# The first group's shifted queries moved ahead, the last group cut in halves of queries, statistics in two pairs

## The chip, the cores and the metric

The kernel runs on all eight cores of one Trainium2 chip. Each core works alone on one half (128 tokens) of one of four sequences; the two cores of a sequence both compute keys and values for all 256 tokens. The time is that of the slowest core on the device, in microseconds. Engines are TensorE (PE), VectorE (DVE), ScalarE (ACT), GpSimd (POOL) and the DMA queues, of which SyncE (SP) issues most.

## The reference

A decoder layer of three parts on x of 4 x 256 x 256, each behind a layer norm and added to x. Only the first is touched:

```
q, k, v = x @ Wq (16 heads of 32), x @ Wk, x @ Wv (4 groups of 32)
q1,q2 = halves of q; k1,k2 = halves of k; rope on all
a1, a2 = softmax(q1 k1^T / 4 + causal), softmax(q2 k2^T / 4 + causal)
out = (a1 - lam * a2) @ v
mean, var of out over tokens and the 32 dims of each head
out = (out - mean) * rsqrt(var + 1e-5) * gn_w + gn_b, times 0.8, @ Wo
```

The other two are a gated product with a context matrix chosen by token id (4 contexts) and a mixture of 8 experts (top 2) with a shared expert.

## The kernel before, in words

Four groups (g = 0 to 3) of four heads share a key head. Tokens are two tiles of 128: t for queries, s for keys; l = 0, 1 counts the two softmaxes. For each group the work goes in these steps, each a function of its own name on each engine:

- `later_high` (ScalarE, L540) and `later_low` (VectorE, L787) split the rotated queries into a high and a low part, `queries` transposes them on TensorE (L1151, four matmuls with an identity, L1146), and a copy takes them from PSUM to `qt`: the first tile on ScalarE (L556), the second on VectorE (L816).
- `scores` (L1159) computes query-major scores in six uses of a ring of three PSUM banks, `maxima` (VectorE, L827) reduces each use to negative row maxima.
- `shift` (GpSimd, L415) writes these maxima into the stacked queries: for t = 0 behind the second maximum, for t = 1 behind the sixth. `shifted` transposes again on TensorE (L1155) and ScalarE copies (L570).
- `scores_t` (L1177) computes the scores key-major, with the maximum taken off by the extra rows, and ScalarE takes their exponential (`exps`, L581) into `probs`. `past` (GpSimd, L448) zeroes what lies in the future, but for the last group, where a mask product does it (L1186).
- `summed` (L1217, L1220) sums the exponentials with ones, `valued` (L1197, L1200) multiplies with v; `outputs` is both. VectorE's `invert` (L833, L835, L837) makes reciprocals and `normalise` (L846) the product; the halves of the two softmaxes are added on GpSimd for the first two groups (`attended`) and on VectorE for the last two (`add_halves`, L851).
- `group_stats` and `group_aggr` (L860, L865) give mean and variance by partition. `group_mean` and `group_var` on TensorE and `group_means`, `group_vars` on VectorE bring them together over the partitions of a head, GpSimd takes the power -1/2 (L487), `centred` (L886) and y follow, and four projections with Wo (L1332) add up in one PSUM bank, on which the next norm (L974) works. `HALVES` says which groups' statistics go together: groups 0 to 2, then group 3.

Each engine works through its own queue in the order written out by hand, and semaphores join them. A second ring of three PSUM banks, numbered by `ring_use` and `query_use`, holds all transposed queries and key-major scores in turn; a use waits until the third one before it has been read (`taken`). TensorE's order is at L1253 to L1334: in the loop of group g stand its shifted queries, the scores of group g + 1, the outputs of group g - 1 and the queries of group g + 2. `warm` (L1097) multiplies a constant to keep TensorE occupied while it would wait. ScalarE and GpSimd also split expert weights into high and low parts (`high_piece`, L587, and `low`, L307) in between, in a fixed order. `row_sums` (L855) sums the rows of x, Wo and the contexts for the following norms' means.

## Time and profile before

| | us |
|---|---|
| median of the runs | 95.24 (95.18 to 97.65) |
| the profiled execution | 95.18 |
| its span, slowest core | 93.5 (cores 92.8 to 93.5) |
| TensorE busy | 84.5 (90%) |
| TensorE weight load busy | 60.9 (65%) |
| VectorE busy | 68.3 (73%) |
| ScalarE busy | 48.2 (52%) |
| GpSimd busy | 59.6 (64%) |

Busy time says how long an engine had work, not that the work was needed: filler products count as busy, and matmuls are pipelined, so that their durations overlap. The sequence of attention goes up to about 61 us, the context part to about 71, the experts to the end. The granted clock of TensorE is 1.000 on the profiled core.

### The profile page before, as it was taken

How to read it: one execution, taken by the hardware profiler on the slowest of the kernel's cores; microseconds unless marked ns; L12 is line 12 of the kernel's file. 1: busy time of each engine (PE TensorE's matmuls, PEld its weight loads, DVE VectorE, ACT ScalarE, POOL GpSimd, SP SyncE). 2: the span in 40 equal slices, each digit the busy share in tenths (PEclk: the TensorE clock that was granted, in tenths of full speed). 3: DMA queues.
4: the chain of work that ended last, by engine and by line, in shares of the span. 5: the costliest groups of instructions: out<-in, count | busy, mean ns of one | idle time of the engine just before them, and what ended most of it. 6: DMA issues, size and time to landing. Idle time of an engine off the chain costs nothing.

```text
span 93.5 us, 1753 instructions; the slowest of 8 cores (92.8 to 93.5 us)
## 1 busy us (share of the span) xinstructions
PE 84.5 (90%) x606; PEld 60.9 (65%) x606; DVE 68.3 (73%) x175; ACT 48.2 (52%) x99; POOL 59.6 (64%) x97
## 2 busy tenths in 40 slices
PE   3967889699779999999999999989899999999980
PEld 1447678467439567945464455749685769999960
DVE  5952896999988679969976999687734487755610
ACT  0512288124997889593865905542490752552400
POOL 5990596312999999699597474458993799800000
PEclk9999999999999999999999999999999999999999
DMA  0969999999998100000000000000000000000001
GB/s 19 209 198 267 319 342 312 321 321 330 316 340 250 37 0 0 0 7 0 4 7 0 0 0 0 0 0 7 0 0 0 0 0 4 0 7 0 0 0 56
DMA packets 5393, 8.58 MB, mean 92 GB/s; under 512 B 548, under 2 KB 4229, under 8 KB 5384
## 3 DMA queue, kind: packets, MB, share of 16 engines
q1 hardware_dynamic: 4808, 8.06, 27.9%
q10 hardware_dynamic: 576, 0.41, 2.0%
q8 instruction: 5, 0.08, 0.4%
q14 instruction: 4, 0.03, 0.1%
HBM read 8.33 MB, written 0.13 MB: 91 GB/s over the span
## 4 chain that ended last, share of the span: by engine, by line
PE 72%; DVE 9%; DMA 7%; ACT 6%; issue 1%; POOL 1%; ACTq 0%; DVEq 0%
PE bank L1146 8%; DMA w_pairs<-dram_w_pairs 7%; PE bank L1188 6%; PE bank L1390 6%; PE bank L1391 5%; PE bank L1217 4%; PE bank L1173 4%; PE bank L1342 4%; PE bank L1351 4%; PE bank L1119 3%; PE bank L1170 3%; PE bank L1197 3%; PE bank L1396 3%; PE bank L1097 3%; PE bank L1332 2%; PE bank L1220 2%
## 5 line engine op out<-in xcount | busy, mean ns | idle before, releaser
L827 DVE TENSOR_REDUCE nmax<-bank 128x2 f32<-128x512 f32 (+1 forms) x24 | 15.2, 680 | 1.5 <-PE bank L1173 1.5
L581 ACT ACTIVATE probs<-bank 128x512 f32<-128x512 f32 x24 | 13.0, 594 | 6.2 <-PE bank L1188 6.2
L307 POOL TENSOR_TENSOR gu_lo<-gu,gu_hi 128x704 fp32r<-128x704 f32 x8 | 13.3, 1686 | 0.5 <-DVE y L966 0.5
L1173 PE MATMUL bank<-kt,qt 128*128 128x256 f32 (+1 forms) x32 | 11.6, 425 | 0.0
L1188 PE MATMUL bank<-qt,kt 128*128 128x512 f32 x24 | 10.1, 456 | 1.0 <-ACT probs L581 0.5
L1097 PE MATMUL bank<-filler 128*128 128x512 bf16 x26 | 8.6, 456 | 1.5 <-DVE filler L731 1.5
L1146 PEld LDWEIGHTS bank<-ident_r,stack_q 128*128 128x128 f32 x64 | 8.5, 190 | 2.0 <-issue 0.6
L1146 PE MATMUL bank<-ident_r,stack_q 128*128 128x128 f32 x64 | 9.1, 275 | 0.3 <-DVE stack_q L780 0.2
L1170 PE MATMUL bank<-mask,ident_b 128*128 128x256 bf16 (+1 forms) x24 | 7.6, 317 | 0.7 <-DVE qt L816 0.7
L1119 PE MATMUL bank<-w_pairs,xt 128*128 128x256 f32 x24 | 6.3, 391 | 1.4 <-DMA w_pairs<-dram_w_pairs 1.4
L448 POOL TENSOR_SCALAR_AFFINE_SELECT probs<-probs 128x512 f32<-128x512 f32 x12 | 7.4, 640 | 0.0
L685 ACT ACTIVATE gate_t<-bank,half_b 128x176 f32<-128x176 f32 (+1 forms) x9 | 3.8, 426 | 6.0 <-PE bank L1396 5.8
L420 POOL TENSOR_SCALAR stack_q<-nmax 128x8 fp32r<-128x8 f32 x8 | 1.9, 242 | 7.5 <-DVE nmax L827 7.5
L1173 PEld LDWEIGHTS bank<-kt,qt 128*128 128x128 f32 x32 | 6.3, 197 | 0.3
L307 POOL TENSOR_TENSOR dn_lo<-dn,dn_hi 128x1024 fp32r<-128x1024 f32 (+1 forms) x3 | 6.5, 2197 | 0.0
L587 ACT ACTIVATE gu_hi<-gu 128x704 fp32r<-128x704 f32 x8 | 6.2, 790 | 0.0
L1188 PEld LDWEIGHTS bank<-qt,kt 128*128 128x128 f32 x24 | 4.3, 191 | 2.5 <-ACT probs L581 0.8
L570 ACT ACTIVATE qt<-bank 128x512 fp32r<-128x512 f32 x8 | 4.9, 607 | 1.6 <-PE bank L1146 1.6
L1097 PEld LDWEIGHTS bank<-filler 128*128 128x128 bf16 x26 | 2.8, 117 | 4.4 <-issue 2.0
L1390 PE MATMUL bank<-gu_hi,xnt 128*128 128x352 f32 x16 | 5.6, 347 | 0.0
L1119 PEld LDWEIGHTS bank<-w_pairs,xt 128*128 128x128 f32 x24 | 4.2, 190 | 2.1 <-DMA w_pairs<-dram_w_pairs 1.8
L1027 DVE SCALAR_TENSOR_TENSOR gate_a<-gate_t,bank 128x176 f32<-128x176 f32 (+1 forms) x9 | 3.2, 356 | 3.0 <-ACT gate_t L685 2.9
(196 smaller groups left out, 219.1 us busy)
## 6 DMA issues: line engine op xcount, KB each, us to landing
gu<-dram_gu SPq DMA_DIRECT2D x4, 704.0 KB, 14.0
dn<-dram_dn SPq DMA_DIRECT2D x1, 1664.0 KB, 18.6
ct<-dram_ctx SPq DMA_DIRECT2D x1, 1024.0 KB, 12.2
sgu<-dram_sgu SPq DMA_DIRECT2D x1, 712.0 KB, 11.1
w_pairs<-dram_w_pairs SPq DMA_DIRECT2D x2, 256.0 KB, 6.4
wo<-dram_wo SPq DMA_DIRECT2D x1, 512.0 KB, 10.0
xt<-dram_xt SPq DMA_DIRECT2D x1, 256.0 KB, 3.1
w_pairs<-dram_w_pairs ACTq DMA_DIRECT2D x1, 256.0 KB, 6.3
```

The source lines that it names most:

```text
L307: return engine.tensor_tensor(lo, w, hi.bitcast(F32), ALU.subtract)
L448: pool.affine_select(block, block, [[0, REP], [1, P]], ALU.is_ge, 0.0, base=0, channel_multiplier=-1).then_inc(a_kept, 1)
L581: act.activation(prob(g, s, t, l), ring_bank(k).rearrange("p (h s) -> p h s", h=REP), ACT.Exp, scale=DH ** -0.5).then_inc(a_taken, 1)
L587: act.activation(hi, w, ACT.Copy).then_inc(w_hi, 1)
L827: dve.tensor_reduce(out, score_bank(g, i).rearrange("p (m s) -> p m s", m=n), AX_X, ALU.max, negate=True).then_inc(a_max, 1)
L1097: pe.matmul(bank[:, b, :], filler[:, 0:P], filler[:, :], start=True, stop=True)
L1119: last = pe.matmul(dst, xt[:, c, t * P:(t + 1) * P], w_pairs[:, k, c, :], start=c == 0, stop=c == ND - 1)
L1146: last = pe.matmul(ring_bank(k)[:, h * P:(h + 1) * P], stack_q[:, t, REP * g + h, :, :, :].rearrange("p l v d -> p (l v d)"), ident_r[:, : ...
L1170: pe.matmul(diagonal, ident_b[:, :], mask[:, :].unsqueeze(1).to_broadcast([P, 2 * len(heads), P]), start=True, stop=False, skip_group_chec ...
L1173: last = pe.matmul(o[:, j, :, :], qt[:, REP * g + h, t * P:(t + 1) * P], kt[:, :, g, 0:n], start=False, stop=True, skip_group_check=True)
L1188: pe.matmul(o, kt[:, l, g, s * P:(s + 1) * P], qt[:, REP * g:REP * (g + 1), t * P:(t + 1) * P], start=not masked, stop=True, skip_group_ch ...
L1390: pe.matmul(o, lhs, rhs[0], start=start, stop=False, skip_group_check=True)
```

## The change

In the first group the shifted queries of the first tile come on TensorE between the fourth and the fifth use of its scores, its first key-major scores right behind the sixth, and the queries of the second group only then; `ring_use` and `query_use` are renumbered to match. ScalarE copies both tiles of the queries of groups 0 and 1. `later_low` of the third group's queries moves behind the second group's maxima, `later_high` behind the first group's second exponentials. The shared expert's high piece and the bias rows move on ScalarE behind the copy of the third group's queries, their low pieces on GpSimd likewise. The row sums of x and Wo move from the phase g = 3 to g = 1.

The last group is done in two halves of queries: 128 queries with sums in bank 2 and values in bank 0, then the other 128 in banks 6 and 7, each with reciprocals, product, sum and statistics of its own, joined by one aggregate. The statistics' pairs are groups 0, 1 and groups 2, 3. The first pair's mean and variance products stand inside the third group's outputs, centring of groups 0 and 1 between the halves, and filler products are fewer.

```diff
@@ -216,6 +218,9 @@
         S_RING, B_RING, SUM_BANK, O_BANK = (0, 1, 2), (3, 4, 5), 6, 7
         inv = bank[:, SUM_BANK, 0:2 * NU]
+        LAST_SUM_BANK, LAST_O_BANK = (2, SUM_BANK), (0, O_BANK)
+        last_inv = [bank[:, b, 2 * P:2 * P + NU] for b in LAST_SUM_BANK]
         MEAN_BANK, FIRST_BANK, PAIR_BANK, KT_BANK = 4, (5, 2), (None, 6, 7), (1, 2)
         DEV_BANK, G_BANK, WO_BANK, WARM_BANK = (0, 4), (1, 3), 0, 2
...
@@ -307,13 +314,13 @@
             return engine.tensor_tensor(lo, w, hi.bitcast(F32), ALU.subtract)
-        HALVES = (slice(0, NG - 1), slice(NG - 1, NG))
+        HALVES = (slice(0, NG // 2), slice(NG // 2, NG))
         ON_POOL = NG - 2
         def summed_halves(g):
-            return (a_ao, g + 1) if g < ON_POOL else (a_ao_last, g - ON_POOL + 1)
+            return (a_ao, g + 1) if g < ON_POOL else (a_ao_last, 1 if g == ON_POOL else 1 + NT)
...
@@ -466,26 +480,27 @@
                 if g == 0:
                     rotated(4)
                     half_routes()
-                for i in ((0,), (1,), (2,), ())[g]:
-                    low(i)
+                if 0 < g < NG - 1:
+                    low(g)
                 if 0 < g <= ON_POOL:
                     attended(g - 1)
                 if g + 1 < NG:
                     shift(g + 1, 1)
                     past(g, 2)
+                if g == NG - 1:
+                    deviations(0)
                 if g > 0:
                     own_tokens(g - 1)
-                if g > 1:
-                    low(g + 1)
+                if g == NG - 2:
+                    low(3)
+                    low(4)
                 if g == 0:
+                    low(0)
                     pool.wait_ge(b_bias_hi, 1)
                     pool.tensor_tensor(bias_rows[:, :], bias_rows[:, :].bitcast(F32), bias_in[:, 1, :], ALU.subtract
                                        ).then_inc(b_bias, 1)
...
@@ -592,33 +608,37 @@
             first_high(0, 1)
             keys(0)
             first_high(1, 1)
-            queries(0, query_use(0, 0))
+            queries(0, 0)
             keys(1)
+            queries(0, 1)
             act.wait_ge(lam_sum, 1)
             act.activation(lam[:, 2:4], lam[:, 0:2], ACT.Exp).then_inc(lam_exp, 1)
             values()
             later_high(2)
-            queries(1, query_use(1, 0))
             for g in range(NG):
                 shifted(g, 0)
                 exps(g, 0)
+                if g == 0:
+                    for t in range(NT):
+                        queries(1, t)
                 shifted(g, 1)
-                if g == 0:
-                    act.wait_ge(s_bias, 32)
-                    act.activation(bias_rows[:, :], bias_in[:, 0, :], ACT.Copy).then_inc(b_bias_hi, 1)
-                if g == 0:
-                    later_high(3)
-                    act.wait_ge(s_sgu, 16)
                 if g == 1:
                     later_high(4)
                     act.wait_ge(s_gu, 16 * (E2 // 2))
-                for i in (range(0, 1), range(1, 3), range(3, 5), range(0))[g]:
+                for i in (range(0), range(1, 3), range(3, 5), range(0))[g]:
                     high_piece(i)
                 exps(g, 1)
+                if g == 0:
+                    later_high(3)
                 exps(g, 2)
                 if g + 2 < NG:
-                    queries(g + 2, query_use(g + 2, 0))
+                    queries(g + 2, 0)
+                if g == 0:
+                    act.wait_ge(s_sgu, 16)
+                    high_piece(0)
+                    act.wait_ge(s_bias, 32)
+                    act.activation(bias_rows[:, :], bias_in[:, 0, :], ACT.Copy).then_inc(b_bias_hi, 1)
...
@@ -850,6 +870,38 @@
                 dve.wait_ge(a_pv_read, g + 1)
                 dve.tensor_tensor(ao[:, g, :], parts_n[:, 0, :], parts_n[:, 1, :], ALU.add).then_inc(a_ao_last, 1)
+            def invert_last(t):
+                dve.wait_ge(a_sum, NG + t)
+                mark(dve.transpose(last_t[:, t, :], bank[:, LAST_SUM_BANK[t], 0:2 * P]))
+                settle()
+                mark(dve.reciprocal(last_inv[t], last_t[:, t, 0:2 * P:VW]))
+                settle()
+                dve.transpose(last_inv_t[:, t, :].rearrange("p (b r) -> p b r", r=VW),
+                              last_inv[t].unsqueeze(2).to_broadcast([P, NU, VW])).then_inc(a_inv, 1)
+            def normalise_last(t):
+                dve.wait_ge(a_inv, NG + t)
+                dve.wait_ge(a_pv, NG + t)
+                dve.wait_ge(*summed_halves(NG - 2))
+                dve.tensor_tensor(parts_n[:, :, t * P:(t + 1) * P], bank[:, LAST_O_BANK[t], 0:2 * P].rearrange("p (l t) -> p l t", l=2),
+                                  last_inv_t[:, t, :].rearrange("p (l t) -> p l t", l=2), ALU.mult).then_inc(a_pv_read, 1)
+            def add_last(t):
+                cols = slice(t * P, (t + 1) * P)
+                dve.wait_ge(a_pv_read, NG + t)
+                dve.tensor_tensor(ao[:, NG - 1, cols], parts_n[:, 0, cols], parts_n[:, 1, cols], ALU.add).then_inc(a_ao_last, 1)
+            def last_stats(t):
+                dve.wait_ge(a_ao_last, 2 + t)
+                mark(dve.bn_stats(gstat_last[:, t, :], ao[:, NG - 1, t * P:(t + 1) * P]))
...
@@ -899,15 +948,13 @@
             keys(1)
             maxima(0, 0)
             maxima(0, 1)
-            queries(0)
             dve.wait_ge(lam_exp, 1)
             mark(dve.tensor_tensor(lam[:, 4:5], lam[:, 3:4], lam[:, 2:3], ALU.subtract))
+            maxima(0, 2)
+            maxima(0, 3)
             later_low(2)
             settle()
             dve.tensor_scalar(lam[:, 5:6], lam[:, 4:5], -LAMBDA_INIT, None, ALU.add).then_inc(lam_ready, 1)
-            maxima(0, 2)
-            maxima(0, 3)
-            queries(1)
             maxima(0, 4)
             maxima(0, 5)
             later_products(3)
@@ -917,20 +964,27 @@
                         maxima(g + 1, i)
                 if g == 0:
                     later_products(4)
-                if g < NG - 2:
-                    later_low(3 + g)
-                if g == NG - 1:
+                if g == 1:
+                    later_low(4)
+                if g == 1:
                     row_sums(s_own, x_own[:, :].unsqueeze(1), 0, 1)
                     row_sums(s_wo, wo, 1, 2)
                     row_sums(s_wo, wo, 3, 2, 2)
+                if g == NG - 1:
+                    group_means(0, HALVES[0])
                 if g > 0:
                     invert(g - 1)
+                    if g == NG - 1:
+                        group_vars(0, HALVES[0])
+                        invert_last(0)
                     normalise(g - 1)
                     if g - 1 >= ON_POOL:
                         add_halves(g - 1)
                 if g + 1 < NG:
                     for i in range(3, S_USES):
                         maxima(g + 1, i)
+                if g == 0:
+                    later_low(3)
                 if g + 2 < NG:
                     queries(g + 2)
                 if g > 0:
@@ -939,26 +993,27 @@
             last = NG - 1
-            invert(last)
-            group_means(0, HALVES[0])
-            normalise(last)
-            group_vars(0, HALVES[0])
-            add_halves(last)
-            group_stats(last)
-            group_aggr(last)
+            normalise_last(0)
+            add_last(0)
+            last_stats(0)
             settle()
             dve.wait_ge(gn_ready, 2)
-            dve.wait_ge(g_own, last)
+            dve.wait_ge(g_own, 2)
             centred(0)
             centred(1)
-            group_means(1, HALVES[1])
-            centred(2)
+            invert_last(1)
+            normalise_last(1)
+            add_last(1)
+            last_stats(1)
+            last_aggr()
             dve.wait_ge(g_half, 1)
             mark(dve.scalar_tensor_tensor(own[:, last, :], ao[:, last, P:], const[:, C_OWN1:C_OWN1 + 1],
                                           own_part[:, last, 0, :], ALU.mult, ALU.add))
+            group_means(1, HALVES[1])
             group_vars(1, HALVES[1])
             settle()
+            dve.wait_ge(g_own, last)
+            centred(2)
             centred(last)
...
@@ -1262,76 +1317,124 @@
             projection(1, 1).then_inc(a_proj, 1)
             keys(1)
             queries(0, 1)
-            pe.wait_ge(s_w3, 16)
-            projection(0, 2)
             pe.wait_ge(a_kt0, 1)
             pe.wait_ge(a_kt1, 1)
             scores(0, 0)
             scores(0, 1)
-            projection(1, 2).then_inc(a_proj, 1)
             pe.wait_ge(a_kt0, NT)
             pe.wait_ge(a_kt1, NT)
             scores(0, 2)
+            pe.wait_ge(s_w3, 16)
+            projection(0, 2)
             scores(0, 3)
-            queries(1, 0)
-            queries(1, 1)
+            shifted(0, 0)
             scores(0, 4)
+            projection(1, 2).then_inc(a_proj, 1)
             scores(0, 5)
...
+            for l in range(2):
+                scores_t(0, 0, l)
+            for t in range(NT):
+                queries(1, t)
+            shifted(0, 1)
+            scores(1, 0)
+            scores(1, 1)
+            scores_t(0, 1, 0)
+            scores(1, 2)
+            scores_t(0, 1, 1)
+            scores_t(0, 2, 0)
+            scores(1, 3)
+            scores_t(0, 2, 1)
+            scores(1, 4)
+            scores(1, 5)
+            for t in range(NT):
+                queries(2, t)
...
+            def last_summed(t):
+                if t == 0:
+                    pe.wait_ge(a_max, S_USES * NG)
+                    pe.wait_ge(*taken(ring_use(NG - 1, S_00 + 1)))
+                else:
+                    pe.wait_ge(a_inv, NG - 1)
+                    pe.wait_ge(*taken(ring_use(NG - 1, S_11 + 1)))
+                cols = slice(t * P, (t + 1) * P)
+                for s in range(t + 1):
+                    for h in range(REP):
+                        src = probs_0[:, (NG - 1) % 2, h, :, cols] if s == 0 else probs_1[:, (NG - 1) % 2, h, :, :]
+                        last = pe.matmul(bank[VW * h:VW * (h + 1), LAST_SUM_BANK[t], 0:2 * P].rearrange("p (l t) -> p l t", l=2),
+                                         ones[:, :], src, start=s == 0, stop=s == t, skip_group_check=True)
+                last.then_inc(a_sum, 1)
+            def last_valued(t):
+                if t == 1:
+                    pe.wait_ge(a_pv_read, NG - 1)
+                cols, weights = slice(t * P, (t + 1) * P), slice(VW * (NG - 1), VW * NG)
+                for s in range(t + 1):
+                    for l, x in enumerate((v, v_second)):
+                        for h in range(REP):
+                            src = probs_0[:, (NG - 1) % 2, h, l, cols] if s == 0 else probs_1[:, (NG - 1) % 2, h, l, :]
+                            last = pe.matmul(bank[VW * h:VW * (h + 1), LAST_O_BANK[t], l * P:(l + 1) * P], x[:, s, weights], src,
+                                             start=s == 0 and l == 0, stop=s == t, skip_group_check=True)
+                last.then_inc(a_pv, 1)
             shifted(NG - 1, 0)
             summed(NG - 2, 0)
             for l in range(2):
                 scores_t(NG - 1, 0, l)
             shifted(NG - 1, 1)
+            pe.wait_ge(gn_ready, 2)
+            pe.wait_ge(a_max, S_USES * NG)
+            group_mean(0, HALVES[0])
             summed(NG - 2, 1)
+            scores_t(NG - 1, 1, 0)
+            group_var(0, HALVES[0])
+            scores_t(NG - 1, 1, 1)
             valued(NG - 2, 0)
-            for l in range(2):
-                scores_t(NG - 1, 1, l)
             scores_t(NG - 1, 2, 0)
+            last_summed(0)
+            scores_t(NG - 1, 2, 1)
             valued(NG - 2, 1)
-            scores_t(NG - 1, 2, 1)
-            outputs(NG - 1)
-            pe.wait_ge(gn_ready, 2)
-            group_mean(0, HALVES[0])
-            warm(WARM_BANK, 2)
-            group_var(0, HALVES[0])
-            warm(WARM_BANK, 7)
-            group_mean(1, HALVES[1])
+            last_valued(0)
+            last_summed(1)
+            last_valued(1)
+            pe.wait_ge(a_pv_read, NG)
             pe.wait_ge(w_mean, 1)
             pe.matmul(bank[:, WO_BANK, 0:D + 1], ident[:, :], x_own[:, :], start=True, stop=False, skip_group_check=True)
-            warm(WARM_BANK, 1)
+            pe.wait_ge(a_inv, NG)
+            warm(WARM_BANK, 4)
+            group_mean(1, HALVES[1])
+            def projected(g):
+                pe.wait_ge(*(g_y, g + 1) if g < NG - 1 else (g_y_last, 1))
+                return pe.matmul(bank[:, WO_BANK, 0:D + 1], y[:, g, :], wo[:, g, :], start=False, stop=g == NG - 1,
+                                 skip_group_check=True)
+            pe.wait_ge(w_mean, 2)
+            projected(0)
             group_var(1, HALVES[1])
-            pe.wait_ge(w_mean, 2)
-            for g in range(NG):
-                pe.wait_ge(*(g_y, g + 1) if g < NG - 1 else (g_y_last, 1))
-                last = pe.matmul(bank[:, WO_BANK, 0:D + 1], y[:, g, :], wo[:, g, :], start=False, stop=g == NG - 1,
-                                 skip_group_check=True)
-            last.then_inc(g_wo, 1)
+            projected(1)
+            warm(WARM_BANK, 3)
+            projected(2)
+            projected(NG - 1).then_inc(g_wo, 1)
             def gates(h, cs, es=range(E1)):
```

## Rows read from the trace of the kernel before

**Rows 1.** The page's chain that ended last, shares of the span by engine.

```profile
...
PE 72%; DVE 9%; DMA 7%; ACT 6%; issue 1%; POOL 1%; ACTq 0%; DVEq 0%
```

**Rows 2.** Busy time of each engine by stretch (length, PE, PEld, DVE, ACT, POOL, clock, DMA).

```profile
...
15.00:28.00 13.00, 10.99 (x61) 7.50 (x60) 11.84 (x24) 7.91 (x18) 7.00 (x14) 1.00 0.99 322
28.00:53.30 25.30, 25.30 (x258) 15.92 (x261) 21.13 (x44) 19.06 (x38) 21.01 (x36) 1.00 0.10 29
53.30:61.00 7.70, 7.62 (x66) 4.82 (x59) 6.64 (x23) 3.01 (x6) 4.52 (x6) 1.00 0.00 0
```

**Rows 3.** Timeline of VectorE, first groups: start us, busy us, engine, line, operation.

```profile
...
26.09 1.09 DVE L780 SCALAR_TENSOR_TENSOR stack_q<-qk,rstd_a,stack_q 128x128 fp32r<-128x128 f32 x2 [0.41 <-ACT stack_q L532]
...
33.11 0.62 DVE L780 SCALAR_TENSOR_TENSOR stack_q<-qk,rstd_a,stack_q 128x128 fp32r<-128x128 f32 x2 [0.72 <-ACT stack_q L532]
...
36.05 1.87 DVE L827 TENSOR_REDUCE nmax<-bank 128x2 f32<-128x512 f32 x3
```

**Rows 4.** Instructions grouped by line and shape, VectorE's query copies.

```profile
...
L816 DVE CAST qt<-bank 128x512 fp32r<-128x512 f32 x4 | 2.7, 686 | 0.0
```

**Rows 5.** Timeline of TensorE, first groups.

```profile
...
27.84 1.59 PE L1146 MATMUL bank<-ident_r,stack_q 128*128 128x128 f32 x12
...
30.21 0.70 PE L1188 MATMUL bank<-qt,kt 128*128 128x512 f32 x2
...
39.32 0.56 PE L1146 MATMUL bank<-ident_r,stack_q 128*128 128x128 f32 x4
```

**Rows 6.** Timeline of ScalarE, first groups.

```profile
...
24.47 0.78 ACT L609 ACTIVATE bias_rows<-bias_in 3x704 fp32r<-3x704 f32 x1
...
25.96 0.78 ACT L587 ACTIVATE sgu_hi<-sgu 128x712 fp32r<-128x712 f32 x1
```

**Rows 7.** Timeline of GpSimd, shift of the third group.

```profile
...
38.34 0.21 POOL L422 TENSOR_TENSOR stack_q<-nmax,stack_q 128x8 fp32r<-128x8 f32 x1
```

**Rows 8.** Timeline of VectorE, last group.

```profile
...
46.84 1.27 DVE L855 TENSOR_REDUCE row_sum<-wo 128x2 f32<-128x512 f32 x2
...
51.34 0.69 DVE L846 TENSOR_TENSOR parts_n<-bank,inv_t 128x512 f32<-128x512 f32 x1 [0.86 <-PE bank L1200]
52.06 0.42 DVE L851 TENSOR_TENSOR ao<-parts_n 128x256 f32<-128x256 f32 x1
...
53.26 0.72 DVE L833 STREAM_TRANSPOSE sums_t<-bank 128x512 f32<-128x512 f32 x1
...
54.95 0.12 DVE L874 COPY gtmp<-bank 128x3 f32<-128x3 f32 x1
55.11 0.40 DVE L876 TENSOR_TENSOR gtmp<-gtmp 128x3 f32<-128x3 f32 x1
...
57.15 0.17 DVE L865 BATCH_NORM_AGGREGATE gmv<-gstat 128x2 f32<-128x6 f32 x1
57.23 0.57 DVE L886 TENSOR_SCALAR own<-own,gtmp,gn 128x128 f32<-128x128 f32 x2
...
60.92 0.49 DVE L974 TENSOR_SCALAR xc<-bank 128x256 f32<-128x256 f32 x1 [0.20 <-PE bank L1332]
```

**Rows 9.** Timeline of TensorE, last group.

```profile
...
50.57 0.43 PE L1200 MATMUL bank<-probs,v 128*32 128x128 f32 x8
...
51.14 0.39 PE L1186 MATMUL bank<-ident_b,mask 128*128 128x512 bf16 x1
...
52.58 0.61 PE L1220 MATMUL bank<-probs,ones 128*32 128x256 f32 x8
...
54.42 0.39 PE L1243 MATMUL bank<-gmv,centre 128*128 128x3 f32 x2
...
58.57 0.28 PE L1250 MATMUL bank<-gtmp,blk 128*128 128x1 f32 x2
58.71 2.17 PE L1332 MATMUL bank<-wo,y 128*128 128x257 f32 x8
```

**Rows 10.** Timeline of GpSimd, power over one group.

```profile
...
59.12 0.55 POOL L487 TENSOR_TENSOR gtmp<-gtmp,const 128x1 f32<-128x1 f32 x1 [1.80 <-DVE gtmp L880]
```

56 lines of the change are left out of this document (29 added, 27 removed).

## The prediction

> **What bounds the kernel now.** I read the chain of waits first: TensorE holds 72% of it and VectorE 9% [rows 1]. The busy time by stage then says where TensorE is the limit. From 28 to 53.3 us it works all 25.30 us, so whatever delays it there is paid in full; from 15 to 28 us it stands for 13.00 - 10.99 = 2.0 us, and from 53.3 to 61 us it looks full but is filled up with filler products [rows 2]. In that last stretch the chain of statistics sets the end, on VectorE: reciprocals at 53.26, the last group's aggregate at 57.15, its norm at 60.92 [rows 8]. The granted clock is 1.00 in all three. So the change aims at two places, 2.0 us of stops early and some 7 us of VectorE work late. What matters is whether VectorE's queue, 91% busy early (11.84 of 13.00), lets it through.
>
> **First group.** Removed from VectorE: two of its four query copies, about 0.6 us each from start to start (0.69 with the end) [rows 4]; ScalarE takes them while it waits. But the low halves for the third group's queries, which end at 26.09 + 1.09 = 27.2 today [rows 3], are now queued behind maxima 3 to 5 of the second group, where they stood ahead of them. Three maxima are 1.87 [rows 3]. Third-group queries can't be transposed before those halves, so today's end becomes 27.2 + 1.8 - 1.2 = 27.8 if VectorE idles as much as today. I keep its idle, since the new order makes the second group's scores wait for the first group's shift, transposes, exponentials and then the copy of the second group's queries, all in series. With a little off, because the first maxima now come straight behind the keys, the transposes start at 27.7, against 27.84 [rows 5]. TensorE stops for about 2.5 us ahead of them in one piece, in place of several short ones: the early gain is 0.1. Bounds: 26.5 if all 1.16 us of VectorE's idle goes, 28.2 if its new wait adds half a microsecond.
>
> **ScalarE behind it.** Between the copy of the third group's queries and that of the second group's shifted ones now stand the high part of the shared weights (0.78) and the bias rows (0.78), about 0.69 each from start to start; both were done earlier, at 25.96 and 24.47 [rows 6]. The first copy starts some 0.6 behind the transposes at 27.7 and takes 0.5, then 1.4, then the shifted copy 0.6: TensorE may go on with the transposed scores at 30.8. Today it does at 30.21 [rows 5]. Delay at this point: 0.6.
>
> **Row sums one phase earlier.** Two sums over wo of 1.27 and one half as wide, 0.3, together 1.5 [rows 8], move from the last group's phase to the second group's, behind the low halves at 33.11 and ahead of the reciprocals that stand ahead of maxima 3 to 5 of the third group, at 36.05 [rows 3]. These maxima release GpSimd's shift, done at 38.34 + 0.21 = 38.55 [rows 7], and that releases the transposes at 39.32 [rows 5]. Slack is 0.77, the sums take 1.5, so 0.73 comes out as a TensorE stop. Both add, as low halves and scores are each 0.6 late already: 1.3 at 39.3 us. VectorE recovers at the next reciprocals, where it idles today, but TensorE, which never idles before 53.3, gives nothing back. What the sums leave free in the last phase is a wait of VectorE anyway. Bounds for this step: 0 (its queue got early enough) to 1.5.
>
> **Last group.** I count this in the time of today's trace and add the 1.3 afterwards. Moved ahead of the third group's last value products on TensorE (50.57) are: mean of the first pair of groups, two pairs of products of 0.39 overlapped, 0.5 (like those at 54.42); its variance 0.1; the halved sum, 0.43 by estimate from the eight products of the same width at 52.58, 0.61 with their pipelined end; and one masked block, a mask product of 0.39 and the scores partly beside it, 0.46 by estimate [rows 9]. They start 1.5 later. VectorE's normalisation, now at 51.34, follows at 52.85 [rows 8]. The first half's reciprocals fit in VectorE's wait in front of it.
> From there to the last aggregate VectorE has today 57.15 - 51.34 = 5.8 us. It keeps the third group's work, 53.26 - 51.34 = 1.9. Then the halves. A 512-wide product takes 0.69 and a 256-wide sum 0.42 [rows 8], so a half's normalisation is 0.42 and its 128-wide sum and statistics 0.29 each: with the waits for its own results about 1.05. Two centrings, 0.57, now stand before the second half and stood behind it. The reciprocals of that half: all of them take 54.95 - 53.26 = 1.7 today, two transposes 0.27 shorter leave 1.15. Its normalisation, sum, statistics and the step to the aggregate 1.2. Sum 1.9 + 1.05 + 0.6 + 1.15 + 1.2 = 5.9. The aggregate starts at 58.75, that is 1.6 later: cutting in halves doubles fixed parts, and VectorE pays them.
> From the aggregate to the norm today 3.8 [rows 8]. Saved: the variance product stands at 58.57, 1.4 behind 57.15 and behind filler and the residual's product; now nothing but its input holds it, the mean product's 0.39 and two instructions of 0.12 and 0.40 like those at 54.95 and 55.11, some 1.0 with the steps between [rows 8, 9]: 0.4 saved. Added: the power over two groups, 0.55 for one today [rows 10], 0.2 more by estimate; and the third group's projection, which today is done before the last y, now waits for the same power and stands before the fourth: a quarter of the 2.17 for four [rows 9], 0.5. Net +0.3, and the norm is 1.9 late. Bounds: 1.0, if the third group's products are no later for VectorE than 0.6; 2.5, if the products between are resumed slowly.
>
> **Sum.** 0.6 + 0.7 + 1.9 = 3.2. Behind the norm no step is edited, and GpSimd's and ScalarE's pieces of the weights shift with the rest; I cost that at nothing, and at 0.3 where these pieces came late. The DMA queues issue as before. The profiled execution took 95.18 with a span of 93.5, and the median shown is 95.24, so both are one base: 95.2 + 3.2 = **98.4 us**, span 96.7. Taking the steps' bounds not all at one end, the forecast's own range is 97.1 to 99.7.
>
> **A rule against it.** TensorE's granted clock is 1.00 in every stretch above, with 2.0 us of idle spread over 13 [rows 2]. The change gathers about 2.5 us in one stop at 25 us, and a like one ahead of the last means, as four filler products stand there where nine do now.
> The Trainium skill, TensorE: Matmul & The Clock Gate, section HAM oscillation, says that such pauses between bursts can bring the array back to half rate; by it the sum would be that of the third rival below, and no stop of this length stands in this trace to try it.
>
> **Rivals.**
> 1. Not slower. It decides at one place, the low halves for the third group's queries. If VectorE is through its queue so early that those queries are transposed by 25.7 instead of 27.7, all of TensorE's 2.0 us of early stops are gone, and with them VectorE is early enough to hide row sums and the two ScalarE pieces: -2.0 + 1.9 gives 95.1. For it: 1.2 us of copies leave a queue that had 1.16 idle. Against: three maxima move in front of the halves, and they alone take those 1.2 back. Chance 0.13.
> 2. Late stage as bought. The halves overlap as meant, VectorE's wait of 0.9 before 51.34 is used and the aggregate comes no later; only the 1.3 of the middle is left: 96.5. Against it is the count of VectorE instructions. Chance 0.10.
> 3. The clock falls to the lower of its two levels, 1.2 GHz, in one of the two stops. Every microsecond of TensorE work done before it rises costs one more; that work is 2 us in the last projections [rows 9] and more behind the early stop: 2 to 3 on top, 100.9. Against: the trace keeps 1.00 over all its stops, each shorter. Chance 0.10.
> 4. The middle is hidden, by an early VectorE or by sums that find a wait, and only the last group's 1.9 comes: 97.1. Chance 0.12.
> The forecast keeps 0.55.
>
> **Numbers.** What can't be told from no change is within 2%, 93.3 to 97.1. Slower by more: 0.52 of the forecast, 0.10 of the third, half of the fourth, 0.68. Within: 0.03, most of the first, all of the second, half of the fourth, 0.25. Faster: 0.07, the first with more gained than costed. The range runs from 95.6, which leaves out most of the first rival, to 100.2, which leaves out the clock's case: these make up the 2 in 10.
>
> **What would show it.** Right, step by step: the third group's first query transposes stand near 27.7 behind an idle of over 2 us that VectorE's low halves end; ScalarE's shifted copy of the second group ends an idle of 0.5 to 0.8 near 30; the shift behind the third group's maxima ends another near 40; the last aggregate starts near 60 and the norm near 64. It would be wrong if TensorE is busy through 25 to 28 us, if the maxima of the third group start under 37 us, or if the norm follows less than 8 us behind the start of the third group's last value products, where today's 60.92 is 10.4 behind 50.57. A granted clock under 1.00 in a stretch would speak for the third rival.

## The result and the profile after

The changed kernel takes 102.28 us (median of 10, 101.08 to 104.79) where the kernel before takes 95.52 on the same chip. The ratio is 1.063, interval 1.060 to 1.066: slower by some 6.0 us, where 3.2 had been forecast. The ratio leaves out the slowest executions of either kernel (of the changed one, those in which some core's mean clock was 0.933 or less), which is why it is less than the ratio of the medians. The profiled execution took 102.01, with a span of 100.3.

The first view is the span and the mean granted clock of each core.

```profile
core 0: 97.9 us, clock 1.000
core 1: 100.2 us, clock 0.949
core 2: 98.9 us, clock 0.966
core 3: 99.3 us, clock 0.966
core 4: 97.8 us, clock 1.000
core 5: 97.6 us, clock 1.000
core 6: 99.1 us, clock 0.966
core 7: 100.3 us, clock 0.949
```

Two losses are on top of each other. The three cores that kept the full clock take 97.6 to 97.9, where before all eight take 92.8 to 93.5: the new order of the work costs about 4.5. The other five had a lower clock for a while and take 98.9 to 100.3. The windows of core 7 show where; the columns are length, busy time of PE, PEld, DVE, ACT and POOL with instructions, granted clock, DMA share and GB/s.

```profile
28.00:32.00 4.00, 3.66 (x21) 3.05 (x20) 2.08 (x3) 2.73 (x5) 3.18 (x4) 0.69 0.52 171
32.00:36.00 4.00, 4.00 (x24) 1.79 (x25) 2.38 (x6) 3.55 (x7) 3.57 (x6) 0.50 0.00 0
...
64.00:68.00 4.00, 4.00 (x13) 2.42 (x13) 2.03 (x7) 1.18 (x2) 2.38 (x2) 0.62 0.00 0
```

The clock of core 7 falls to its lower level behind each of the two long stops of TensorE, around 25 to 27.6 and around 60 to 62.7 us. The other four fall behind one of the two or both, and core 1 also once before, at 0.69 from 8 to 12 us. On core 4 all these windows are at 1.00, with stops as long (2.31 and 2.37). The timelines of TensorE on core 7 and core 4 show the first stop, and what eight equal products behind it take at either level.

```profile
27.62 1.56 PE L1201 MATMUL bank<-ident_r,stack_q 128*128 128x128 f32 x12 [2.31 <-DVE stack_q L800]
33.44 1.94 PE L1272 MATMUL bank<-probs,ones 128*32 128x512 f32 x8
```

```profile
27.27 1.56 PE L1201 MATMUL bank<-ident_r,stack_q 128*128 128x128 f32 x12 [2.31 <-DVE stack_q L800]
30.54 0.70 PE L1243 MATMUL bank<-qt,kt 128*128 128x512 f32 x2 [0.76 <-ACT qt L586]
31.93 1.07 PE L1272 MATMUL bank<-probs,ones 128*32 128x512 f32 x8
39.12 0.39 PE L1225 MATMUL bank<-mask,ident_b 128*128 128x512 bf16 x1 [0.78 <-DVE nmax L847]
40.90 0.50 PE L1243 MATMUL bank<-qt,kt 128*128 128x512 f32 x1 [0.32 <-DVE qt L836]
41.24 0.56 PE L1201 MATMUL bank<-ident_r,stack_q 128*128 128x128 f32 x4
54.39 0.43 PE L1255 MATMUL bank<-probs,v 128*32 128x128 f32 x8
61.35 0.38 PE L1298 MATMUL bank<-gmv,centre 128*128 128x2 f32 x2 [2.37 <-DVE gmv L903]
```

I read the cost of the order on core 4, since no clock disturbs it. Cores don't start together, so both kernels are set against one early instruction, the transposes of the first group's second tile: 14.44 on the profiled core before, 13.87 here. Core 4 of the changed kernel therefore counts 0.57 more. VectorE of core 4:

```profile
26.28 0.93 DVE L800 SCALAR_TENSOR_TENSOR stack_q<-qk,rstd_a,stack_q 128x128 fp32r<-128x128 f32 x2
33.44 1.10 DVE L800 SCALAR_TENSOR_TENSOR stack_q<-qk,rstd_a,stack_q 128x128 fp32r<-128x128 f32 x2 [0.71 <-ACT stack_q L547]
38.38 1.87 DVE L847 TENSOR_REDUCE nmax<-bank 128x2 f32<-128x512 f32 x3
40.17 0.68 DVE L836 CAST qt<-bank 128x512 fp32r<-128x512 f32 x1
61.09 0.20 DVE L903 BATCH_NORM_AGGREGATE gmv<-gstat_last 128x2 f32<-128x12 f32 x1
65.35 0.49 DVE L1029 TENSOR_SCALAR xc<-bank 128x256 f32<-128x256 f32 x1 [0.71 <-PE bank L1428]
```

| event, aligned | before | after | later by | forecast |
|---|---|---|---|---|
| third group's query transposes | 27.84 | 27.84 | 0.0 | -0.1 |
| transposed scores of the second group | 30.21 | 31.11 | 0.9 | 0.6 |
| third maximum and on of the third group (VectorE) | 36.05 | 38.95 | 2.9 | 2.1 |
| third group's shifted transposes | 39.32 | 41.81 | 2.5 | 1.3 |
| third group's last value products | 50.57 | 54.96 | 4.4 | 2.8 |
| last aggregate | 57.15 | 61.66 | 4.5 | 2.9 |
| norm | 60.92 | 65.92 | 5.0 | 3.2 |

The column before is [rows 3, 5, 8, 9]. The early transposes of core 4 happen to be 0.4 ahead of those of the same core before, 14.29 (core 4 of the other runs has them anywhere from 13.3 to 14.2), so its span grows by 4.5 where the work behind them is 5.0 late. From the norm to the end both kernels take 32.5, as forecast. What is left to settle is how the 2.5 of the middle and the 2.5 of the last group divide, and what the clock takes.

### The profile page after: what moved, and what is told of

The parts are those of the page before. It is cut to its first block, busy times and chain, and to the rows that moved or that the text cites. A ratio compares the mean times of both kernels' runs of the same rounds, so it can differ in the third digit from the quotient of the medians.

```text
span 100.3 us, 1806 instructions; the slowest of 8 cores (97.6 to 100.3 us)
## 1 busy us (share of the span) xinstructions
PE 88.1 (88%) x627; PEld 64.0 (64%) x627; DVE 68.0 (68%) x180; ACT 49.8 (50%) x101; POOL 59.3 (59%) x97
## 4 chain that ended last, share of the span: by engine, by line
PE 65%; DVE 18%; DMA 6%; ACT 4%; issue 2%; POOL 1%; ACTq 0%; DVEq 0%
PE bank L1201 6%; DMA w_pairs<-dram_w_pairs 6%; PE bank L1243 6%; PE bank L1493 5%; DVE nmax L847 5%; PE bank L1494 5%; PE bank L1272 4%; PE bank L1445 4%; PE bank L1454 4%; PE bank L1228 3%; PE bank L1174 3%; PE bank L1428 3%; PE bank L1252 3%; PE bank L1499 3%; PE bank L1225 2%
## 5 line engine op out<-in xcount | busy, mean ns | idle before, releaser
L597 ACT ACTIVATE probs<-bank 128x512 f32<-128x512 f32 x24 | 13.5, 597 | 10.3 <-PE bank L1243 10.2
L314 POOL TENSOR_TENSOR gu_lo<-gu,gu_hi 128x704 fp32r<-128x704 f32 x8 | 13.3, 1685 | 0.5 <-DVE y L1021 0.5
L1228 PE MATMUL bank<-kt,qt 128*128 128x256 f32 (+1 forms) x32 | 12.3, 449 | 0.0
L1201 PEld LDWEIGHTS bank<-ident_r,stack_q 128*128 128x128 f32 x64 | 9.1, 199 | 4.1 <-DVE stack_q L800 2.6
## 6 DMA issues: line engine op xcount, KB each, us to landing
ct<-dram_ctx SPq DMA_DIRECT2D x1, 1024.0 KB, 11.9
```

What stands on the lines that cost most here:

```text
L314: return engine.tensor_tensor(lo, w, hi.bitcast(F32), ALU.subtract)
L597: act.activation(prob(g, s, t, l), ring_bank(k).rearrange("p (h s) -> p h s", h=REP), ACT.Exp, scale=DH ** -0.5).then_inc(a_taken, 1)
L1201: last = pe.matmul(ring_bank(k)[:, h * P:(h + 1) * P], stack_q[:, t, REP * g + h, :, :, :].rearrange("p l v d -> p (l v d)"), ident_r[:, : ...
L1228: last = pe.matmul(o[:, j, :, :], qt[:, REP * g + h, t * P:(t + 1) * P], kt[:, :, g, 0:n], start=False, stop=True, skip_group_check=True)
```

## The experiments

Theory: all 5.0 is order of work, in four separable parts (ScalarE's two pieces, row sums, pairs, halves), and the clock takes the rest because TensorE stands over two microseconds twice. Rivals: one part carries it all, or the clock is a symptom without a price.

**Fillers in both stops.** The changed kernel, only with filler products where it stands.

```diff
+            pe.wait_ge(a_mul, NG - 1)
+            warm(O_BANK, 10)
             for t in range(NT): queries(2, t)
...
-            warm(WARM_BANK, 4)
+            warm(WARM_BANK, 14)
```

> The changed kernel with ten more filler products of TensorE (0.22 us each, 2.2 together) in each of its two long stops: ahead of the third group's query transposes, and ahead of the last pair's means. Theory A, the granted clock fell because TensorE stood still for 2.3 us in one piece: no core shows a clock under 1.00, all cores take the 97.6 to 97.9 us of the undisturbed ones, and the time is about 99.4 us, 1.9 less than the changed kernel's 101.3. Theory B, the clock falls for another reason (the die's load, or the new order of the products): cores under 1.00 remain, time 101 or more. The fillers could also be in the way of real work, if the stops end earlier than seen: then up to 0.5 slower than 99.4 with the clock at 1.00.

Measured: 101.06 (median of 4), ratio 1.054 (1.046 to 1.063), 1.7 above the time expected. In the profiled execution no core's clock fell behind the two stops any more, and seven cores kept 1.00, at 97.8 to 98.7. Core 1 fell all the same (99.5), but elsewhere, at 0.78 and 0.79 in the windows from 8 to 12 and 12 to 16, behind a wait of 1.20 for the first weights. So the fills do what they are for, and there is a third place. In three of the four executions some core was at 0.983 or less; the fourth, with none, took 100.12. Where the clock fell is seen in the profiled one alone.

**The first part alone, the second part alone.** One run undoes the halves and pairs, the other the new order of the first group with ScalarE's pieces and the row sums.

```diff
# first part alone
-        HALVES = (slice(0, NG // 2), slice(NG // 2, NG))
+        HALVES = (slice(0, NG - 1), slice(NG - 1, NG))
...
# second part alone
-                if g == 1:
+                if g == NG - 1:
                     row_sums(s_own, x_own[:, :].unsqueeze(1), 0, 1)
...
```

> The first part of the change alone (order of the first groups, ScalarE's two pieces, row sums in the second group's phase), the last group and the statistics as before. From the core whose clock stayed at 1.00 the first part cost 2.45 us at the shifted queries of the third group. Theory A: 93.3 + 2.45 gives 95.7 us on undisturbed cores, and cores whose clock falls behind the early stop take 1 to 2 more: time 97.7 undisturbed-only, 98.5 to 99.3 for the slowest core, no fall of the clock near 64 us. Rival, the prediction's own size of the first part (1.3): 96.5. Rival, TensorE's later work makes the loss good: under 96.

> The second part of the change alone (last group in halves, statistics in two pairs), the first groups, ScalarE's pieces and the row sums as before. By the core at full clock the part costs 2.5 us: 95.2 + 2.5 = 97.7, and 98.5 to 99 where the clock falls behind the stop ahead of the last means. The prediction had 1.9: 97.1. Rival, the row sums that this version keeps ahead of the reciprocals stand in the way of the new means: 0.5 more. No fall of the clock near 28 us by theory A, one there by theory B.

Measured: 100.2 (median of 4, 98.34 to 100.83) and 99.79 (median of 4, ratio 1.043, 1.034 to 1.053). Of the cores that kept the clock, at 0.998 or more, two take 95.3 with the first part and a third 96.4, its early transposes only at 15.00; with the second part one takes 96.1. From the early transposes to the end it is 93.5 - 14.44 = 79.1 before, 95.3 - 13.93 = 81.4 with the first part, 96.1 - 14.21 = 81.9 with the second and 97.8 - 13.87 = 83.9 with both: 2.3 and 2.8 more, together 5.1 where both together take 4.9. They add; neither hides behind the other. The clock falls behind the stop that each has, and not where the other's would be; besides, three cores of the two runs also had it below 0.70 from 8 to 12 us, among them core 5 of the first part, the slowest at 98.5. Windows of core 4 of the first part alone, then of core 3 of the second part alone:

```profile
28.00:32.00 4.00, 3.58 (x16) 2.96 (x15) 1.88 (x3) 2.97 (x6) 3.27 (x2) 0.58 0.34 101
...
60.00:68.00 8.00, 7.76 (x50) 5.98 (x51) 6.15 (x19) 3.48 (x8) 4.81 (x7) 1.00 0.01 2
```

```profile
28.00:36.00 8.00, 7.94 (x81) 5.48 (x81) 6.47 (x12) 6.60 (x13) 7.83 (x12) 1.00 0.30 80
60.00:64.00 4.00, 3.82 (x13) 2.71 (x14) 2.32 (x11) 0.91 (x2) 1.11 (x2) 0.58 0.01 4
```

**Row sums put back, then ScalarE's pieces too.** Both on top of the fillers.

```diff
-                if g == 1:
+                if g == NG - 1:
                     row_sums(s_own, x_own[:, :].unsqueeze(1), 0, 1)
...
# and in the second run: g = 0's two pieces ahead of the copy
-                if g + 2 < NG:
-                    queries(g + 2, 0)
                 if g == 0:
                     act.wait_ge(s_sgu, 16)
                     high_piece(0)
...
+                if g + 2 < NG:
+                    queries(g + 2, 0)
```

> The changed kernel with the fillers of e1_fills, and the row sums of x and Wo back in the last group's phase. The step of the row sums was put at 0.7 us. At full clock TensorE waited 0.78 us for the third group's fourth maximum and 0.32 for the fourth group's query copy, both behind the sums in VectorE's queue. If both waits come from the sums: 1.1 less than e1_fills, about 98.3. If the late low halves are enough to cause them: less than 0.4. If the sums then delay the last group: no gain.

> e4_fills_sums with ScalarE's two pieces (high part of the shared weights, bias rows) ahead of the copy of the third group's queries instead of behind it. TensorE's wait of 0.76 us for the shifted copy of the second group should go: undisturbed cores from 96.5 to 95.8 us. Rival, the copy behind the pieces is now itself late, or VectorE's chain takes the wait over at the next maxima: no change, 96.5.

Measured: 100.77 (median of 6, 98.69 to 101.98; ratio 1.036, 1.029 to 1.043) and 97.84 (median of 5; ratio 1.027, 1.025 to 1.029). The cores that kept the clock go from 97.8 to 98.7 down to 96.3 to 97.0, and to 94.8 to 96.1. TensorE's third-group shifted transposes on core 4 of each, with the early transposes they are set against, first the fillers alone, then row sums back, then the pieces too:

```profile
13.97 0.61 PE L1201 MATMUL bank<-ident_r,stack_q 128*128 128x128 f32 x4
41.33 0.56 PE L1201 MATMUL bank<-ident_r,stack_q 128*128 128x128 f32 x4
```

```profile
39.94 0.56 PE L1201 MATMUL bank<-ident_r,stack_q 128*128 128x128 f32 x4
37.07 1.88 DVE L847 TENSOR_REDUCE nmax<-bank 128x2 f32<-128x512 f32 x3
```

```profile
39.22 0.56 PE L1201 MATMUL bank<-ident_r,stack_q 128*128 128x128 f32 x4
36.35 1.87 DVE L847 TENSOR_REDUCE nmax<-bank 128x2 f32<-128x512 f32 x3
```

Less their early transposes (13.97, 14.07, 14.22) they stand at 27.36, 25.87 and 25.00, before at 39.32 - 14.44 = 24.88. Row sums cost 1.5, the pieces 0.9, and 0.1 is left: the middle is settled. The maxima give the reason. They are late by 2.9, 1.4 and 0.5, and TensorE by 2.5, 1.0 and 0.1. The slack between them is 0.4 each time, not the 0.77 of the forecast.

**Pairs without halves.** The second part alone, with the last group done whole, and six fillers in place of four.

```diff
-            last_summed(0)
...
-            last_valued(0)
-            last_summed(1)
-            last_valued(1)
+            outputs(NG - 1)
```

> e3_tail_only without the cut in halves: the last group whole as before, but the statistics in the pairs of the change, their first products inside the third group's outputs, the projections split as in the change. Theory C, halving doubles the fixed parts of VectorE's chain: of the 2.7 us that the tail cost undisturbed cores, 1.5 go, undisturbed cores at 94.4 us. Rival D, the place of the means' products and the late projection of the third group are the cost: only 0.5 goes, 95.4. Rival E, the pairs alone help: under 93.2.

Measured: 96.91 (median of 5), ratio 1.018 (1.015 to 1.020). VectorE on core 4 of this run, whose early transposes are at 14.11, then on core 7 of the second part alone, at 14.21; an aggregate and the norm each:

```profile
57.65 0.17 DVE L910 BATCH_NORM_AGGREGATE gmv<-gstat 128x2 f32<-128x6 f32 x1
62.31 0.49 DVE L1018 TENSOR_SCALAR xc<-bank 128x256 f32<-128x256 f32 x1 [0.71 <-PE bank L1403]
```

```profile
59.04 0.20 DVE L896 BATCH_NORM_AGGREGATE gmv<-gstat_last 128x2 f32<-128x12 f32 x1
63.30 0.49 DVE L1022 TENSOR_SCALAR xc<-bank 128x256 f32<-128x256 f32 x1 [0.71 <-PE bank L1411]
```

Against before (42.71 and 46.48 by the same count) pairs alone are late by 0.8 and 1.7, with the halves by 2.1 and 2.6. The halves cost 1.3 at the aggregate and give back 0.4 behind it, so 0.9 in all, where 1.5 had been expected; the pairs cost 0.8 ahead of it and 0.9 behind it.

**The first part as it might have been.** Low halves behind the second group's fourth maximum, the shared weights' high piece ahead of the third group's copy, bias rows later still, row sums and last group as before.

```diff
-                if g == 0:
-                    later_low(3)
...
                     for i in range(3, S_USES):
                         maxima(g + 1, i)
+                        if g == 0 and i == 3:
+                            later_low(3)
```

> The first part of the change with its three costs taken out, last group as before: low halves of the third group's queries on VectorE behind the second group's fourth maximum, not the sixth; the shared weights' high part on ScalarE ahead of the copy of those queries, the bias rows behind the shifted copy of the second group; row sums in the last phase. If VectorE's queue is what held the first part: query transposes at 26.4 instead of 27.7 us, undisturbed cores at 92.2 us against 93.2, time 94.2. Rival, the 1.2 us are given back at the next maxima of VectorE: 93.2 and no change of time.

Measured: 98.11 (median of 4, 96.5 to 98.71). Core 3, which kept the clock, takes 93.0, that is as before, but TensorE still stood 2.1 us at the same place, on most cores the clock fell behind it, and the slowest took 97.0. The low halves had been put 1.2 earlier and took 1.91 instead of 0.93: something else was in their way.

**Fillers at the start of the kernel before**, since in the fillers run a core had fallen there.

```diff
             last.then_inc(a_mean, 1)
+            warm(7, 4)
```

> The kernel before with four more filler products of TensorE behind the first means, where it waits for the first weights. In e4 the core that took 100.3 us had waited 2.37 us for these weights and had its clock at 0.62 and 0.52 in the two following stretches, core 0 waited 0.61 us and kept 1.00. Theory: disturbed runs of every version begin with that stop. With the fillers no core shows less than 1.00 near 10 us; undisturbed time the same 95.2, or 0.2 more where fillers stand in the way. Rival: clocks under 0.99 and times of 97 remain as often.

Measured: 95.27 (median of 10), all between 95.01 and 95.51; ratio 0.999 (0.996 to 1.002). The 13 executions of the kernel before beside it go from 94.96 to 97.75, five of them at 96.0 or more. The fillers change nothing of the usual time and, in these ten executions, take the late cores away.

**All three fillers in the changed kernel.**

> The changed kernel with filler matmuls in all three stretches in which TensorE stands for over a microsecond: four behind the first means, ten ahead of the third group's transposes, ten ahead of the last means. Theory (4.4 us are order of work, about 1.8 us are the clock): no core below 0.99, spans 97.6 to 98.4, time 99.6 to 99.9. Rival (the whole loss is order of work, the clock costs nothing): time 101.3 as before the fillers. Rival (fillers delay the matmuls behind them): spans over 98.8.

Measured: 100.46 (median of 4, 100.26 to 101.02), ratio 1.057 (1.052 to 1.062). In the profiled execution no core was below 1.00, spans 97.6 to 98.8; in the one of 101.02 four cores were at 0.971 to 0.980. The time is 0.5 above what I expected, so I had given the clock too much. With the clock held the loss is 5.4; without the fillers it is 6.0. The clock's own share is 0.6, and by the two intervals it may be 0.1 to 1.1. That is its share by the ratios. By the medians the changed kernel loses 102.28 - 95.52 = 6.8 and this run 100.46 - 95.17 = 5.3, 1.5 less. The fillers cost nothing of their own: from the early transposes to the end core 4 takes 97.8 - 13.81 = 84.0 here and 97.8 - 13.87 = 83.9 without them.

**The reordered first part with fillers; and with GpSimd out of the way.**

```diff
# second run: GpSimd's two pieces leave their place beside the low halves,
# and four fillers stand in the stop in place of eight
-                if g == 0:
-                    rotated(4)
-                    half_routes()
...
+                if g == 0:
+                    rotated(4)
+                if g == NG - 1:
+                    half_routes()
```

> The version with only the first part of the change and everything of it reordered (low halves behind the second group's fourth maximum, ScalarE's second piece ahead of the third group's copy, row sums in the last phase, last group as before), with fillers in its stop and at the start. Theory: no core below 0.99, spans 92.5 to 93.2, time 94.6 to 95.1, no more than 0.6 below the kernel before. Rival (the stop of 2.1 us still costs order): spans over 93.8, time over 95.6.

> The run above with two pieces of GpSimd's work (the rotation for the fifth piece and the halves of the routes) moved away from beside the low halves of the second group's shifted queries. Theory (VectorE's two-input operations are slow because GpSimd works beside them): the pair takes at most 1.2 us instead of 1.91, the third group's transposes start 0.7 to 1.0 earlier (about 26.2), spans 92.0 to 92.6, time 94.0 to 94.5. Rival (the pair is slow for another reason): the pair stays over 1.7 us and the time stays that of the run above.

Measured: 95.53 (median of 12), ratio 1.004 (1.002 to 1.006), spans 92.5 to 93.8; and 94.86 (median of 12), ratio 0.996 (0.993 to 0.999), spans 92.3 to 92.9. The first is 0.4 above the range I gave, the second 0.4 above its own, but what slowed the low halves shows clearly. VectorE and GpSimd on core 4 of the first of these runs, then VectorE and TensorE on core 4 of the second:

```profile
25.02 1.91 DVE L799 SCALAR_TENSOR_TENSOR stack_q<-qk,rstd_a,stack_q 128x128 fp32r<-128x128 f32 x2
25.01 0.73 POOL L419 TENSOR_TENSOR qk<-rope 128x256 f32<-128x256 f32 x1
25.70 1.09 POOL L412 TENSOR_TENSOR half_routed<-routed,const 128x512 f32<-128x512 f32 x1
```

```profile
25.35 0.60 DVE L800 SCALAR_TENSOR_TENSOR stack_q<-qk,rstd_a,stack_q 128x128 fp32r<-128x128 f32 x2
26.00 1.56 PE L1199 MATMUL bank<-ident_r,stack_q 128*128 128x128 f32 x12
38.23 0.50 PE L1241 MATMUL bank<-qt,kt 128*128 128x512 f32 x1 [0.33 <-DVE qt L836]
38.57 0.56 PE L1199 MATMUL bank<-ident_r,stack_q 128*128 128x128 f32 x4
```

And the next pair of low halves in the second run, with what GpSimd did beside it:

```profile
31.25 2.13 DVE L800 SCALAR_TENSOR_TENSOR stack_q<-qk,rstd_a,stack_q 128x128 fp32r<-128x128 f32 x2 [0.71 <-ACT stack_q L546]
31.29 1.68 POOL L499 TENSOR_TENSOR bias_rows<-bias_rows,bias_in 3x704 fp32r<-3x704 f32 x1
```

The same two instructions take 1.91 beside GpSimd's products and 0.60 without, and the transposes behind them start at 26.00 - 14.12 = 11.9 behind the early ones, where before it is 13.4. Of these 1.5 only 0.4 arrive at 38.57, where TensorE waits for VectorE's copy. The rest is lost on VectorE at the next pair: it starts 1.5 earlier than before (31.25 - 14.12 = 17.1 against 33.11 - 14.44 = 18.7), comes to lie beside GpSimd's bias rows, takes 2.13 in place of 0.62 and ends when it ended before, at 19.3. The move took the conflict away at one pair and put it at the next; no run took it away from both.

**GpSimd's move in the kernel before.** Is it the move alone that gains?

> The kernel before with two things of the run above and nothing else: fillers at the start and in front of the first means, and GpSimd's rotation for the fifth piece and halves of the routes behind the second mask of the first group and in its last phase. It tells whether the 0.3 to 0.4 us by which that run beats the kernel before are GpSimd's move or the first part of the change. Theory (the move alone buys it): the low halves that took 1.09 beside GpSimd take at most 0.7, and the third group's transposes, which waited for them, start up to 0.4 earlier; spans 92.4 to 93.2, time 94.7 to 95.0. Rival (in the old order the move buys nothing, since the third group's copies and exponentials set the pace): time 95.1 to 95.4, and the reordered first part is what brings the rest.

Measured: 95.81 (median of 12) beside 96.28 of before, ratio 1.001 (0.998 to 1.005). The low halves take 0.61 (the next pair 1.38, 0.61 on the same core before), yet TensorE's transposes don't come earlier: core 4 has them 26.84 - 13.43 = 13.4 behind the early ones, as before. In the old order ScalarE's exponentials hold TensorE just ahead of them:

```profile
26.27 0.50 PE L1190 MATMUL bank<-qt,kt 128*128 128x512 f32 x1 [0.50 <-ACT probs L582]
26.84 1.36 PE L1148 MATMUL bank<-ident_r,stack_q 128*128 128x128 f32 x10
```

So the gain of 0.4% needs both, the new order of the first group and a GpSimd that leaves VectorE alone at 25 us. The version of the run before this one is the quickest found here.

## Why the prediction was right or wrong

The direction was right and the time wrong: 98.4 with a range to 100.2 against 101.2 by the ratio (102.28 as median). Point by point:

- **First group: held.** Transposes 0.1 earlier were forecast, 0.0 came; a stop of about 2.5, it is 2.31 and VectorE's low halves end it, as written. Taking copies off VectorE bought nothing, because the maxima took their place.
- **ScalarE behind it: right mechanism, small.** 0.6 forecast, 0.9 at the transposed scores, behind a wait of 0.76 for ScalarE's copy. The run with the pieces moved gave 0.9 back.
- **Row sums: the step that failed.** "Slack is 0.77, the sums take 1.5, so 0.73 comes out as a TensorE stop." The slack was read from GpSimd's shift alone. But what stands behind these maxima on VectorE is its copy of the fourth group's queries, and TensorE's scores ahead of the transposes wait for that; they also wait for the maxima themselves, which free their banks. Both waits are in the rows above (0.78 for nmax, 0.32 for qt). By that path the slack is 0.4. And VectorE was later than thought, 2.9 and not 2.1: the low halves at 33.44 took 1.10 in place of 0.62 [rows 3], 0.5, and ScalarE's delay was 0.3 more. Together 2.9 - 0.4 = 2.5 in place of 1.3.
- **Last group: right mechanism, too small.** 2.5 in place of 1.9. TensorE's additions ahead of the value products cost 1.9 instead of 1.5, VectorE's distance to the aggregate grew by 0.1, as forecast (5.9 for 5.8), and from aggregate to norm 0.5 more, not 0.3. Halves cost more than they saved, as the count of fixed parts said.
- **Behind the norm: held**, 32.5 in both.
- **The clock, rival 3 with 0.10: the chance was the mistake.** It was priced at 2 to 3 on the core that falls; core 7 is 2.5 over core 4, 0.3 of it there already at the early transposes. The argument against it, that the trace kept 1.00 over all its shorter stops, said nothing of the longer ones, which the forecast itself counted. On the chip's time it is worth 0.6 by the ratios, 1.5 by the medians. The forecast took the Trainium skill, TensorE: Matmul & The Clock Gate, section HAM oscillation, as a rule against the change: pauses between bursts can bring the array back to half rate. The pauses told of there are waits for DMA, these are waits for VectorE. By that rule the time was to be the third rival's; the trace agrees on five of eight cores, at 0.50 in the worst window, and core 4 with the same stop shows that it is no certainty.
- **Rivals 1, 2 and 4 fell.** The queries were not early, the aggregate was 2.0 late by itself, and the middle cost more, not nothing.

Of the 2.8 between forecast and result, 1.2 is the middle, 0.6 the last group, 0.6 the clock. The remaining 0.4 is between one core and the slowest of eight, and stays unexplained.

The 0.5 by which the low halves at 33.44 were longer is GpSimd's work beside them again. The changed kernel itself shows it, by its cores: where a clock fall had made the pair late enough to miss GpSimd's mask, it was quick. Core 4, then core 2:

```profile
33.14 1.27 POOL L462 TENSOR_SCALAR_AFFINE_SELECT probs<-probs 128x512 f32<-128x512 f32 x2
```

```profile
33.69 1.22 POOL L462 TENSOR_SCALAR_AFFINE_SELECT probs<-probs 128x512 f32<-128x512 f32 x2
35.02 0.61 DVE L800 SCALAR_TENSOR_TENSOR stack_q<-qk,rstd_a,stack_q 128x128 fp32r<-128x128 f32 x2
```

On core 4 the pair at 33.44 stands beside the mask and takes 1.10; on core 2 the mask is over at 34.9 and the pair takes 0.61. Cores 3, 6 and 7, whose pairs start in between, take 0.72, 0.92 and 0.79.

What stays open: how much a given piece of GpSimd's work adds was not worked out; the bias rows stood beside a pair of 1.44 in one run, for its first 1.0, and beside one of 2.13 in another, for 1.7. What decides which cores fall in clock behind equal stops wasn't found.

## What to carry to other kernels

When work moves up on an in-order engine, read the slack from everything that the delayed instructions release, also the bank they free and the copy queued behind them; the nearest release decides. If a change gathers idle time of TensorE in one stop, put filler products there before judging the order, so that the clock doesn't blur it. And when two engines share work on the same data, look at what a pair of instructions takes at each place where it runs: a duration that varies threefold here came from the other engine's work beside it. Moving that work helps only as far as it doesn't land beside the next such pair.

## What the hardware showed that I had not expected

**Two-input products of VectorE beside GpSimd.** A pair of low halves took between 0.60 and 2.13 us with equal shapes: 0.60 with GpSimd idle or nearly so, 1.10 and 1.38 beside a mask, 1.91 beside two products, 2.13 beside the bias rows. The Trainium skill, SBUF — State Buffer, section Who interferes with whom, says that a VectorE instruction with two inputs in SBUF contends with a GpSimd instruction that reads SBUF. The trace agrees: 1.91 beside two GpSimd products, 0.60 with them moved; and 2.13 where the move had put the bias rows beside the next pair.

**A late first transfer can cost the clock.** With equal code, the fillers and row sums run had one core that waited longer for its first weights. A window of that core, 5:

```profile
8.00:12.00 4.00, 3.37 (x13) 3.08 (x14) 1.25 (x4) 0.00 (x0) 0.00 (x0) 0.62 1.00 329
```

The same window of core 0, which kept its clock:

```profile
8.00:12.00 4.00, 3.33 (x22) 2.78 (x20) 3.23 (x12) 0.96 (x3) 2.01 (x5) 1.00 1.00 319
```

And the timeline of TensorE at the first use of these weights, of core 5 and then of core 0:

```profile
8.63 1.77 PE L1174 MATMUL bank<-w_pairs,xt 128*128 128x256 f32 x4 [2.37 <-DMA w_pairs<-dram_w_pairs]
...
7.24 1.10 PE L1174 MATMUL bank<-w_pairs,xt 128*128 128x256 f32 x4 [0.61 <-DVE xt L770]
```

Core 5 took 100.3, core 0 96.5. The use comes 1.4 later, and the rest of the 3.8 is there by the early transposes (17.84 against 14.04), behind work at the lower clock. The length of the wait alone doesn't decide it: 1.20 came before a fall in the run with two fills, while the profiled core before waited 1.36 and kept 1.00. Four fillers ahead of this wait kept every core of the profiled execution at 0.997 or more, in each of the five kernels that had them.
